# Reordering small steps in the second attention of a two-block transformer kernel: negated maxima, low parts, the ring of PSUM banks and the asking for MLP weights

**Profiler page.** One profiled execution on the slowest core, in us unless ns is written; L12 is line 12 of the kernel. 1 busy time (PEld: TensorE's weight loads), 2 busy tenths in 40 slices (PEclk: granted clock), 3 DMA queues, 4 the chain that ended last, 5 costly groups with the idle time before them and its releaser, 6 DMA issues.

```text
span 2970.6 us, 39022 instructions
## 1 busy us (share of the span) xinstructions
PE 2846.2 (96%) x14525; PEld 2022.9 (68%) x14525; DVE 1221.8 (41%) x1861; ACT 974.4 (33%) x1479; POOL 907.7 (31%) x708
## 2 busy tenths in 40 slices
PE   7999999999999999988999999999989999999998
PEld 5788887788888888843444444444437888888887
DVE  5444544532212222466555555555555322122121
ACT  1232232233323333333444434434442222222221
POOL 0001000011011111067777768777760000000000
PEclk9999999999999999999999999999999999999999
DMA  5312113310011110210011010110114110011100
GB/s 203 135 46 86 52 46 120 129 67 21 26 46 46 46 46 14 89 49 24 9 58 43 22 54 11 54 57 8 57 58 135 61 46 14 32 46 46 46 32 15
DMA packets 107147, 162.71 MB, mean 55 GB/s; under 512 B 17488, under 2 KB 34104, under 8 KB 107080
## 3 DMA queue, kind: packets, MB, share of 16 engines
q1 hardware_dynamic: 107080, 161.80, 16.1%
HBM read 127.62 MB, written 33.88 MB: 54 GB/s over the span
## 4 chain that ended last, share of the span: by engine, by line
PE 86%; issue 4%; DVE 3%; ACT 3%; DMA 2%; POOL 1%; SPq 1%; ACTq 0%; DVEq 0%; POOLq 0%
PE psum L1161 24%; PE psum L1163 23%; PE psum L1162 23%; PE psum L1434 4%; PE psum L1423 4%; PE psum L1451 3%; PE psum L1213 2%; DVE row_max_heads L838 1%; PE psum L1437 1%; ACT probabilities_T L1108 1%; PE psum L1462 1%; PE psum L1185 1%; POOL work L494 1%; PE psum L1468 1%; DMA weight_stage<-in_W 1%
## 5 line engine op out<-in xcount | busy, mean ns | idle before, releaser
L1161 PE MATMUL psum<-pe_operands 128*128 128x512 f32 x3200 | 1287.3, 402 | 20.7 <-DVE pe_operands L781 8.7
L1163 PE MATMUL psum<-pe_operands 128*128 128x512 f32 x3200 | 1250.9, 391 | 0.0
L1162 PE MATMUL psum<-pe_operands 128*128 128x512 f32 x3200 | 1250.3, 391 | 0.0
L1161 PEld LDWEIGHTS psum<-pe_operands 128*128 128x128 f32 x3200 | 602.1, 188 | 313.7 <-issue 130.6
L1163 PEld LDWEIGHTS psum<-pe_operands 128*128 128x128 f32 x3200 | 602.2, 188 | 129.5
L1162 PEld LDWEIGHTS psum<-pe_operands 128*128 128x128 f32 x3200 | 603.3, 189 | 114.4
L781 DVE TENSOR_TENSOR pe_operands<-work,pe_operands 128x512 fp32r<-128x512 f32 x256 | 188.6, 737 | 1005.6 <-ACT pe_operands L1042 1005.6
L1108 ACT ACTIVATE probabilities_T<-psum 128x1024 f32<-128x1024 f32 x256 | 248.2, 1022 | 468.7 <-PE psum L1437 468.7
L494 POOL TENSOR_TENSOR work<-work 128x512 f32<-128x512 f32 x128 | 173.4, 1373 | 707.9 <-DVE work L809 403.5
L838 DVE TENSOR_REDUCE row_max_heads<-psum 128x2 f32<-128x1024 f32 x256 | 301.2, 1218 | 212.7 <-PE psum L1423 212.4
L534 POOL TENSOR_TENSOR probability_sums<-probability_sums,probabilities_T 128x512 f32<-128x512 f32 x248 | 322.5, 1335 | 7.6 <-ACT probabilities_T L1108 7.6
(11 more groups left out here) (106 smaller groups left out, 1723.4 us busy)
## 6 DMA issues: line engine op xcount, KB each, us to landing
work<-in_x SPq DMA_DIRECT2D x16, 1024.0 KB, 6.7
work<-x_after_a SPq DMA_DIRECT2D x16, 1024.0 KB, 6.7
weight_stage<-in_W SPq DMA_DIRECT2D x64, 256.0 KB, 3.0
work<-x_after_b SPq DMA_DIRECT2D x16, 1024.0 KB, 5.6
work<-x_after_c SPq DMA_DIRECT2D x16, 1024.0 KB, 5.6
conditioning_weights<-in_Wc SPq DMA_DIRECT2D x6, 2048.0 KB, 12.2
work<-gates SPq DMA_DIRECT2D x32, 256.0 KB, 6.1
x_after_a<-work SPq DMA_DIRECT2D x8, 1024.0 KB, 4.3
```

What stands on the lines that cost most here:

```text
L1161: pe.matmul(out, xh, wh, start=start, stop=False)
L1162: pe.matmul(out, xh, wl, start=False, stop=False)
L1163: return pe.matmul(out, xl, wh, start=False, stop=stop)
```

**Old kernel.**

- median of three runs: 2971.45 us
- profiled execution, its own time: 2972.37 us
- its span in the profile: 2970.6 us
- TensorE busy, share of the span: 2846.2 us, 96%
- VectorE: 1221.8 us, 41%
- ScalarE: 974.4 us, 33%
- GpSimd: 907.7 us, 31%
- stretch 1460 to 1580 us (phase C): TensorE, GpSimd busy: 113.28, 90.18 of 120 us

**Reference program.**

```python
xn = layer_norm(x, norm1_g, norm1_b) * (1 + scale_msa) + shift_msa
q, k, v = heads(xn @ Wq), heads(xn @ Wk), heads(xn @ Wv)     # 16 heads of 32
q = q * cos + rotate_half(q) * sin
k = k * cos + rotate_half(k) * sin
attn = softmax(q @ k.T * 32 ** -0.5)
x = x + gate_msa * ((attn @ v) @ Wo)
xn = layer_norm(x, norm2_g, norm2_b) * (1 + scale_mlp) + shift_mlp
x = x + gate_mlp * (gelu(xn @ W1) @ W2)
```

**Modification.** Five things. ScalarE negates the maxima of the next group ahead of the step's two exponentials, where it did so behind them; and it normalises the next input (steps 3 and 4) at the end of the step. VectorE makes the low parts of groups 3 and 1 a step later (5 and 14), and normalises group 1 a step earlier (11). The ring's unused entry stands ahead of the last step's entries, where it stood at the end. The loads of the second MLP's chunks 2 to 5 are issued earlier in the last attention sequence, and chunks 2 and 3 are split in its steps 13 and 14. For the first MLP, chunks 4 and 5 are asked for at the end of phase A, where it was at the start of phase B.

```diff
@@ ring_order
         if t == TT - 1:
             order.append(("M", g + 1))
-    return order + [None]
+        if c == STEPS - 2:
+            order.append(None)
+    return order
@@ sync engine, c_body
                 denominators(n, 1)
+                if last:
+                    for j in range(2, 4):
+                        load_unit(W_FIRST[PD] + j)
                 if not first:
                     store(phase, n - 1)
                     load_residual(phase, n)
                 denominators(n, 2)
                 if last:
+                    for j in range(4, 6):
+                        load_unit(W_FIRST[PD] + j)
                     denominators(n, KC - 1)
-                    for j in range(2, 4):
-                        load_unit(W_FIRST[PD] + j)
@@ sync engine, body
-                if first and phase in (PB, PD):
-                    for j in range(4, 6):
-                        load_unit(W_FIRST[phase] + j)
...
-                    for j in range(8 if phase == PB else 4):
+                    for j in range(8 if phase == PB else 6):
                         load_unit(W_FIRST[phase + 1] + j)
@@ vector engine, mlp_body
-                    if first and j + 2 < FC:
+                    ahead = j + (2 if phase == PB else 4)
+                    if first and ahead < FC:
...
-                        split_chunk(phase, j + 2)
+                        split_chunk(phase, ahead)
@@ vector engine, c_body
-                    if c == 4 and not first:
+                    if c == 5 and not first:
                         low(n - 1, 3)
...
+                    if c == 11:
+                        normalise(n, 1)
                     if c == 12:
-                        normalise(n, 1)
                         low(n, 0)
-                    if c == 13:
+                    if c == 14:
                         low(n, 1)
...
-                    if last and c in (9, 10):
+                    if last and c in (9, 10, 13, 14):
                         if c == 9:
                             dve.wait_ge(c_qk, 2 * KC * B)
-                        split_chunk(PD, c - 9)
+                        split_chunk(PD, (9, 10, 13, 14).index(c))
@@ scalar engine, c_body
+                    if t == TT - 1 and not (last and g == KC - 1):
+                        minus_max(g + 1)
                     exponential(c, 0)
                     exponential(c, 1)
...
                     if t == TT - 1 and not (last and g == KC - 1):
-                        minus_max(g + 1)
                         evacuate_m(g + 1)
-                    if c in (3, 4):
-                        normalise_x(range(2 * (c - 3), 2 * (c - 2)))
...
                     if c in (12, 13):
                         normalised_hi(n, c - 12)
+                    if c in (3, 4):
+                        normalise_x(range(2 * (c - 3), 2 * (c - 2)))
```

**Predicted.** The prediction took TensorE to set the pace in the second attention, losing short recurring waits. It summed 23 + 4 + 18 + 2 = 47 us, less 2 us for new waits: 45 us less, 2926 us, between 2914 and 2941 us.

**Effect.** The edit saved 1.5% of the run time.

The changed kernel takes 2927.67 us (median of four runs, 2925.31 to 2931.38), against 2971.49 us for the kernel before, measured beside it: a ratio of 0.9851, 95% interval 0.9835 to 0.9866, so 43.8 us less. The profiled execution, the fastest of the four, spans 2923.5 us where that of before spans 2970.6 us, 47.1 us less. TensorE's share of the span goes from 96% to 97%, and its busy time falls only from 2846.2 to 2841.1 us. So 42.0 of the 47.1 us came out of TensorE's idle time; both traces hold 39022 instructions.

A forecast was written before the change was run, and what follows sets the result against it.

The forecast's parts named there:

- Negating the maxima first costs ScalarE nothing, 23 us gained: Second attention, every fourth step: transposes' 24.3 us of waits for negated maxima; 23 us counted as gained, without ScalarE waiting.
- The fear that exponentials would now stand behind late maxima: Strongest way to slower: some 31 group ends at 1.8 us cost 56 us, about 2980 us; slower given 0.03.
- The first and the last of three low-part waits go and half of the middle one, 18 us: Second attention, row maxima late behind low parts: 1.53 + 0.64 + 0.42 = 2.6 us in each of seven sequences.
- The ring's gap brings 4 us: Sequence starts: first scores wait 4.8 us in all for copied rows of maxima; gap one step earlier gains 4 us.
- new waits cost 2 us: Second attention: 2 us taken off, above all for the last step's scores waiting for the exponentials of the step before.
- Asking sooner for the second MLP's chunks brings 2 us: Second MLP's first sequence: 3 us for a split chunk, less up to 2 us for crowded VectorE; 2 us in the sum.

**Why the prediction was right in its total, and which of its terms missed.**

**The main cause.** TensorE had waited some 6.7 us in each sequence of the second attention, at steps that ScalarE or VectorE reached late because of the order of their own lists; moving those entries took the waits away. The negated maxima moved alone gave 2950.82 us and the low parts moved alone 2950.18 us, against 2971.9 us: 21.1 and 21.7 us, which in sum are nearly all of the measured 43.8 us. TensorE's idle time in the second attention fell from 61.8 to 16.6 us.

**Negating the maxima first costs ScalarE nothing, 23 us gained: right in the steady sequences.** Between the phase's first and last transpose the transposes' waits fell from 25.8 to 2.8 us, 23.0 us. The prediction had counted its 23 us on the 24.3 us of waits up to 2120 us alone, where the fall is 21.5 us; the 2.8 us that stay belong to the phase's first maxima, which have no exponentials in front of them. Not all of it was time gained: with this move alone 3.6 us came back in the waits for the row maxima, and TensorE's idle time in the second attention fell by 17.5 us. The fear that exponentials would now stand behind late maxima, which would have made about 2980 us, showed in the first sequence: there ScalarE stood 1.29 us for the last maxima before it could negate them, and TensorE's next scores waited 0.60 us more for the exponentials. In the steady sequences only the sequence's last step waits for exponentials, 0.32 us.

**The first and the last of three low-part waits go and half of the middle one, 18 us: the total somewhat small, the middle wait mis-sized.** Up to 2120 us the row maxima's waits fell by 18.8 us (27.3 to 8.5) in the changed kernel and by 19.4 us (to 7.9) with the low parts moved alone; over the whole second attention they fell by 20.5 us (32.2 to 11.7) in the changed kernel. But the wait of 0.84 us, whose low part still follows its high part in the same step, was counted as half gone and went wholly in the steady sequences. The operation that normalises had stood in front of that low part and now runs a step earlier. Before, the low part started 0.49 us after its high part was written; in the changed kernel VectorE stands free 0.37 us for the high part, starts as soon as it is written, and takes 1.47 us where it took 1.78 us. That the earlier start and the shorter time (0.8 us in sum) are what took the wait away is read from the two traces; no run has the normalising moved alone.

**The ring's gap brings 4 us and new waits cost 2 us: right in sign.** The 4.8 us for the copied rows of maxima went; waits for exponentials of 3.5 us, part of them from the first sequence, stand against them. With the gap put back in the changed kernel the median was 2930.01 us against 2927.67 us, with intervals that overlap, and 5.3 us of waits for the copied rows returned in the trace; TensorE's idle time in the second attention was 20.7 us against 16.6 us.

**Asking sooner for the second MLP's chunks brings 2 us: the step that failed, in its sign.** The prediction counted 3 us for the split chunk, less up to 2 us for VectorE's crowding. The 3.1 us did go, but two longer waits came. The splits of two more chunks run in VectorE's list at the end of the attention: there the last sums of probabilities start behind one that takes 1.90 us (0.68 + 1.22) and behind a low part of 0.67 us that its own move put there, and TensorE's wait for them is 3.8 us, against 1.3 us before and 1.9 us with the weights put back. In the MLP, splitting four chunks ahead puts the low part that TensorE needs next behind a load that isn't needed yet: VectorE stood 12.21 us for that load, and TensorE 5.96 us, where before VectorE had stood 7.27 us for a chunk that TensorE needed sooner, and TensorE 3.1 us. The stretch from the last transpose of maxima to the end grew from 766.9 to 771.1 us, and TensorE's idle time in it from 25.7 to 29.8 us. With the old order put back it was 769.0 us, with 26.3 us of idle time, and the kernel took 2923.51 us against 2927.67 us; so by the profile the new order cost 2 us of the span and 3.5 us of waiting, while the intervals of the two timings overlap. The Trainium skill, page "PSUM — Partial Sum Buffer", section "Engine vs sequencer instructions", says that the queues of ScalarE, VectorE and GpSimd are strictly first in, first out. The trace agrees with that: no low part passed the split in front of it in those 12.21 us.

**Why the total still fell within 2 us of 2926 us.** By the profile the second attention lost 47.8 us where 43 us had been counted (23 + 4 + 18 less 2), and the second MLP took 4.2 us more where 2 us less had been counted; the misses have opposite signs, so that the total came this close is in part luck. Of the excess in the attention, 2.7 us is lower busy time of TensorE (856.85 to 854.18 us); a part of it is the clock, as the last section shows.

**What stays open.** How much of the ring's 2.3 us is real, and what the first MLP's early chunks are worth: its wait for a split chunk fell from 2.7 to 1.3 us in the trace, no run has it alone, and the start of the second attention hardly tells: three kernels with the old order there came to its first transpose of maxima at 1281.2, 1282.2 and 1285.1 us (the last is the kernel before), three with the new order at 1278.1, 1281.0 and 1281.6 us (the last is the changed kernel).

**What to carry to other kernels.**

When the busiest engine loses short waits that recur at the same step, ask for each one which entry of the releasing engine's list stands in front of the one awaited, and whether that entry is needed so soon; waits with different culprits can be counted one by one and their gains summed (here 21.1 us for the maxima alone and 21.7 us for the low parts alone, of 43.8 us in all). Prefetching through an engine that works in order is another matter: asking for more ahead on an engine that also makes the next operand puts that operand behind a transfer, and a load that is late then stops the engine even where its data are not needed yet (12.21 us of VectorE and 5.96 us of TensorE here). Ask also what stands in front of the load in the list of the engine that issues it: here it was issued 5.9 us after its slot was free.

**What the runs showed of the hardware that was not expected.**

The same subtraction of 128x512 elements on VectorE took 0.69 us when GpSimd was idle; when GpSimd was busy it took 1.47 us at one place and 0.63 us at another, all in the changed kernel. Rows of VectorE and of GpSimd:

```profile
1598.91 1.28 POOL L496 TENSOR_TENSOR work<-work 128x512 f32<-128x512 f32 x1
1599.28 1.47 DVE L870 TENSOR_TENSOR pe_operands<-work,pe_operands 128x512 fp32r<-128x512 f32 x1 [0.37 <-ACT pe_operands L1088]
1600.14 1.76 POOL L513 TENSOR_TENSOR work<-work 128x512 f32<-128x512 f32 x1
...
1611.98 1.82 POOL L536 TENSOR_TENSOR probability_sums<-probabilities_T 128x512 f32<-128x512 f32 x1
1612.05 0.63 DVE L870 TENSOR_TENSOR pe_operands<-work,pe_operands 128x512 fp32r<-128x512 f32 x1
...
2176.99 0.69 DVE L870 TENSOR_TENSOR pe_operands<-work,pe_operands 128x512 fp32r<-128x512 f32 x1 [0.70 <-ACT pe_operands L1088]
```

GpSimd was busy for 3.00 of the 3 us from 1598 to 1601 us and for none from 2176 to 2179 us. At 1599.28 us a GpSimd instruction had 0.91 us left (1598.91 + 1.28 - 1599.28); by an estimate from these rows, standing for that rest and then running 0.63 us makes 1.54 us, close to the 1.47 us. At 1612.05 us it was GpSimd's instruction that took longer, 1.82 us where the three of its line in front of it took 3.76 us. So a busy GpSimd alone does not make the subtraction long, and the two engines seem to stand for each other. The Trainium skill, page "SBUF — State Buffer", section "Who interferes with whom", says that a VectorE instruction with two inputs in SBUF contends with a GpSimd instruction that reads SBUF. The durations agree with that, and no run here separates it from other causes.

A wait can cost more than its own length. In the kernel before, the group after one of the 0.79 us waits, at 1640.16 us, took 2.09 us instead of 1.14 us, with a granted clock of 0.66 in the 5 us around it (stretches of 60 us and more of that trace show 0.98 to 1.00), so that most of them ran at 1.2 GHz and the rest at 2.4 GHz; at the starts at 1520.97 and 1760.92 us, behind the same wait, it took 1.14 us and the clock stayed at 1.00. The 120.76 us between the starts at 1640.16 and 1760.92 us, against 119.19 us elsewhere, show the price: 1.6 us. The same was seen after the wait of 5.96 us for a low part, where nine matmuls took 0.63 us or more instead of 0.39 us.
